# Four pipeline stages instead of three in the layer loop of a decoder block, with scores and values in halves

### What is the reference?

```python
for i in range(DEPTH):        # DEPTH = 6, DIM = 128, 16 heads of 64, window 32, DIM_INNER = 341
    x = attn_layer(shift_tokens(x), Wqkv[i], q_scale[i], k_scale[i], Wo[i]) + x
    x = ffn_layer(shift_tokens(x), ln_g[i], ln_b[i], W1[i], b1[i], W2[i], b2[i]) + x

def attn_layer(x, Wqkv, qs, ksc, Wo):
    q, k, v = heads(split(x @ Wqkv))
    q, k = l2norm(q) * qs, l2norm(k) * ksc
    q, k = rotary(q), rotary(k)                  # k with the inverse scale
    return local_attention(q, k, v) @ Wo         # softmax over own and previous window

def ffn_layer(x, g, bln, W1, b1, W2, b2):
    xn = (x - mu) / sqrt(var + 1e-5) * g + bln
    a, gate = split(xn @ W1 + b1)
    return a * gelu(gate) @ W2 + b2
```

### Which lines change?

- Four stages: in one iteration the units i, i-1, i-2 and i-3 are worked on. The feed-forward matmuls, gelu, gating, second feed-forward matmul and residual move to the fourth stage. The loop has n + 3 iterations instead of n + 2.
- The high and low parts of x have two buffers; those of the next unit are made near the end of an iteration.
- The 128 small matmuls of scores and those of values are issued in two halves of 64, with projections between them.
- The three feed-forward matmul pairs all use one bank, one after another, each after the gating of the one before.
- The transpose of the first tile's attention output moves to the iteration after its values. The third transpose of q and k is copied out at the end of its own iteration.
- The tenth projection stands between the halves of the second tile's scores.
- GpSimd interleaves the normalising of one unit's second tile with the adds of the next unit's first tile.
- w_o has a load and a semaphore of its own, issued ahead of the others, as soon as the layer before has made its last output projection; the wait for the other feed-forward weights is now at the transpose back of the layer norm.
- ScalarE's order is changed to follow (not shown in the diff below): exp of tile 1 of unit i-2 and the first gelu of unit i-3 stand at the start of the iteration, the third gelu and then exp of tile 0 of unit i-1 in its middle.

```diff
@@ -119,8 +119,8 @@
     scales = sb("qk_scales", [P, 2, 2, DH])
     base = sb("rotary_base", [P, 2, 2, NT, DH])
     tab = sb("rotary_tables", [P, 2, 2, NT, DH])
-    xh = sb("xs_hi", [P, T], F32R)
-    xl = sb("xs_lo", [P, T], F32R)
+    xh = [sb(f"xs_hi{p}", [P, T], F32R) for p in range(2)]
+    xl = [sb(f"xs_lo{p}", [P, T], F32R) for p in range(2)]
     sq = sb("squares", [P, 2, CH])
     tc = sb("times_cos", [P, 2, CH])
@@ -151,7 +151,6 @@
     maskb = sb("window_mask", [P, NT, DH], BF16)
     Dk, C, A, Bk, E = bank[0:2], bank[2], bank[3:5], bank[5:7], bank[7]
@@ -162,7 +161,8 @@
     wdma = [cnt(f"wqkv_chunk_loaded{c}", 16) for c in range(NCH)]
     whi = cnt("wqkv_hi", NCH)
     wlo = cnt("wqkv_lo", NCH)
-    fdma = cnt("ffn_weights_loaded", 16 * 11)
+    odma = cnt("w_o_loaded", 16)
+    fdma = cnt("ffn_weights_loaded", 16 * 10)
     sdma = cnt("qk_scales_loaded", 16 * 6)
@@ -222,14 +222,14 @@
         n = L * B
-        for i in range(n + 2):
+        for i in range(n + 3):
             l, j = divmod(i, B)
-            on = (i < n, 1 <= i <= n, 2 <= i)
+            on = (i < n, 1 <= i <= n, 2 <= i <= n + 1, 3 <= i)
             if on[0] and j == 0:
                 layer_start(l)
             new = l if on[0] and j == 0 else None
             ffn = l if on[0] and j == 2 else None
-            body(i, j, i % 2, on, l == 0, new, ffn)
+            body(i, j, i % 2, on, new, ffn)
     def nothing(l):
@@ -250,13 +250,17 @@
                     dst = dst.rearrange("k (g d) -> k g d", d=DH)
                 sp.dma_start(dst, src).then_inc(wdma[c].sem, 16)
+            def load_wo(l):
+
+                sp.wait_ge(wo_done.sem, wo_done.at(l * B, 0))
+                sp.dma_start(wo[:, :, :], wo_d[l].rearrange("(g p) n -> p g n", p=P)).then_inc(odma.sem, 16)
+
             def load_ffn(l):
                 sp.wait_ge(w2_done.sem, w2_done.at(l * B, 0))
                 sp.sem_inc(passed, 1)
                 sp.wait_ge(fin.sem, fin.at(l * B, 0))
                 s = fdma.sem
-                sp.dma_start(wo[:, :, :], wo_d[l].rearrange("(g p) n -> p g n", p=P)).then_inc(s, 16)
                 sp.dma_start(w1[:, :], w1_d[l]).then_inc(s, 16)
                 sp.dma_start(w2[:, 0:2, :], w2_d[l, 0:256, :].rearrange("(k p) n -> p k n", p=P)).then_inc(s, 16)
-                body(l * B + 1)
-                load_ffn(l)
-                if l + 1 < L:
-                    load_first_chunks(l + 1)
-                    load_scales(l + 1)
-                for j in range(2, B - 1):
-                    body(l * B + j)
-                u = l * B + B - 1
-                spread_v(u, u % 2, 0)
-                if l + 1 < L:
-                    load_last_chunks(l + 1)
-                spread_v(u, u % 2, 1)
+                for j in range(B):
+                    u = l * B + j
+                    if j == 2:
+                        load_wo(l)
+                    spread_v(u, u % 2, 0)
+                    if j == 2:
+                        load_ffn(l)
+                        if l + 1 < L:
+                            load_first_chunks(l + 1)
+                            load_scales(l + 1)
+                    if j == B - 1 and l + 1 < L:
+                        load_last_chunks(l + 1)
+                    spread_v(u, u % 2, 1)
@@ -413,23 +413,23 @@
                 pool.wait_ge(ln_eps.sem, ln_eps.at(u, 1))
                 nc.gpsimd.tensor_tensor(rv[:, :, 0], mv[:, :, 1], lnh[:, :], ALU.pow).then_inc(ln_root.sem, 1)
-            def body(i, j, p, on, layer0, new, ffn):
-                s1, s2, s3 = on
+            def body(i, j, p, on, new, ffn):
+                s1, s2, s3, s4 = on
                 if s2:
                     inv_norms(i - 1, 1)
-                    for f in range(4, 8):
-                        norm(i - 1, f)
-                if s1:
-                    for f in range(4):
+                for f in range(4):
+                    if s2:
+                        norm(i - 1, 4 + f)
+                    if s1:
                         add(i, f)
+                if s1:
                     inv_norms(i, 0)
-                if s3:
-                    ln_rstd(i - 2)
-                if s1:
                     for f in range(4):
                         norm(i, f)
                     for f in range(4, 8):
                         add(i, f)
+                if s3:
+                    ln_rstd(i - 2)
             units(body, tables)
@@ -446,11 +446,11 @@
                 act.wait_ge(proj.sem, proj.at(l * B - 1, NCH + c + 1))
                 nc.scalar.activation(wh[:, c, :], wst[:, c % STAGE, :], ACT.Copy).then_inc(whi.sem, 1)
-            def x_hi(u, j, layer0):
-                if not layer0:
-                    act.wait_ge(fin.sem, fin.at(u - B, 2))
-                act.wait_ge(proj.sem, proj.at(u, 0))
-                nc.scalar.activation(xh[:, :], XT[:, j, 0:T], ACT.Copy).then_inc(xs_hi.sem, 1)
+            def x_hi(u):
+                j = u % B
+                act.wait_ge(fin.sem, fin.at(u - B, 2))
+                act.wait_ge(proj.sem, proj.at(u - 1, 0))
+                nc.scalar.activation(xh[u % 2][:, :], XT[:, j, 0:T], ACT.Copy).then_inc(xs_hi.sem, 1)
             def square(u, k):
...
                 pe.wait_ge(kept.sem, kept.at(u, f))
                 for g in range(4):
                     mm = nc.tensor.transpose(C[:, g * P:(g + 1) * P], U[:, t, c, g * P:(g + 1) * P], ident[:, :])
                 mm.then_inc(turned.sem, 1)
-            def scores(u, p, t):
-                pe.wait_ge(kept.sem, kept.at(u, 4 * (t + 1)))
-                pe.wait_ge(shifted.sem, shifted.at(u, 2 * t))
-                for a in range(2):
-                    nc.tensor.matmul(A[a][:, :], identb[:, :], maskb[:, t, :].unsqueeze(1).broadcast_to([P, G, DH]),
-                                     start=True, stop=False, skip_group_check=True)
-                for g in range(G):
+            def scores(u, p, t, half):
+                if half == 0:
+                    pe.wait_ge(kept.sem, kept.at(u, 4 * (t + 1)))
+                    pe.wait_ge(shifted.sem, shifted.at(u, 2 * t))
+                    for a in range(2):
+                        nc.tensor.matmul(A[a][:, :], identb[:, :], maskb[:, t, :].unsqueeze(1).broadcast_to([P, G, DH]),
+                                         start=True, stop=False, skip_group_check=True)
+                for g in range(4 * half, 4 * half + 4):
                     for w in range(QW):
...
@@ -644,13 +644,14 @@
                                              prob[t][:, 4 * h + g, :, :].rearrange("p a d -> p (a d)"), ident[:, :])
                 mm.then_inc(p_turned.sem, 1)
-            def values(u, p, t):
-                pe.wait_ge(p_kept.sem, p_kept.at(u, 2 * t + 2))
-                pe.wait_ge(v_spread[0].sem, v_spread[0].at(u, 16 * 16))
-                if t:
-                    pe.wait_ge(v_spread[1].sem, v_spread[1].at(u, 16 * 14))
-                pe.sem_inc(passed, 1)
-                for g in range(G):
+            def values(u, p, t, half):
+                if half == 0:
+                    pe.wait_ge(p_kept.sem, p_kept.at(u, 2 * t + 2))
+                    pe.wait_ge(v_spread[0].sem, v_spread[0].at(u, 16 * 16))
+                    if t:
+                        pe.wait_ge(v_spread[1].sem, v_spread[1].at(u, 16 * 14))
+                    pe.sem_inc(passed, 1)
+                for g in range(4 * half, 4 * half + 4):
                     for w in range(QW):
...
@@ -684,22 +685,22 @@
                     mm = nc.tensor.transpose(E[:, t * P:(t + 1) * P], xs[:, t * P:(t + 1) * P], ident[:, :])
                 mm.then_inc(lna.sem, 1)
-            def ln_back(u):
+            def ln_back(u, ffn):
+                if ffn is not None:
+                    pe.wait_ge(fdma.sem, fdma.at(ffn, 16 * 10))
                 pe.wait_ge(xn_made.sem, xn_made.at(u, 2))
                 for t in range(NT):
                     mm = nc.tensor.transpose(E[:, t * P:(t + 1) * P], xn[:, t, :], ident[:, :])
                 mm.then_inc(lnb.sem, 1)
-            def hidden(u, k, turned_unit):
+            def hidden(u, k):
                 o, m = FK[k]
                 if k == 0:
                     pe.wait_ge(xnT_kept.sem, xnT_kept.at(u, 1))
-                elif k == 1:
-                    pe.wait_ge(kept.sem, kept.at(turned_unit, 8))
                 else:
-                    pe.wait_ge(hact.sem, hact.at(u, 1))
-                nc.tensor.matmul(HB[k][0:m, 0:T], w1[:, o:o + m], xnT[:, :], start=True, stop=True)
-                nc.tensor.matmul(HB[k][0:m, T:2 * T], w1[:, FI + o:FI + o + m], xnT[:, :], start=True, stop=True).then_inc(hid.sem, 1)
+                    pe.wait_ge(hact.sem, hact.at(u, k))
+                nc.tensor.matmul(E[0:m, 0:T], w1[:, o:o + m], xnT[:, :], start=True, stop=True)
+                nc.tensor.matmul(E[0:m, T:2 * T], w1[:, FI + o:FI + o + m], xnT[:, :], start=True, stop=True).then_inc(hid.sem, 1)
             def ffn_out(u):
                 pe.wait_ge(hact.sem, hact.at(u, 3))
```

(257 more changed lines are left out.)

31 lines of the change are left out of this document (14 added, 17 removed).

### What did one profiled run look like?

The page is one execution under the profiler, slowest core; times in us unless marked ns, Lnnn a source line. Parts: engine busy times, 40 slices in busy tenths (PEclk is TensorE's granted clock), DMA queues, the critical chain, the costliest instruction groups (busy, mean ns, idle before and its releaser), DMA issues. The chain is left out here.

```text
span 2288.7 us, 80547 instructions
## 1 busy us (share of the span) xinstructions
PE 1855.4 (81%) x32778; PEld 1405.4 (61%) x32778; DVE 1675.8 (73%) x3371; ACT 1233.5 (54%) x2229; POOL 1325.2 (58%) x2356
## 2 busy tenths in 40 slices
PE   2257777479898888888888888888889888888986
PEld 1114455357676676767676766776667766766774
DVE  4455656477888878788778787878887788877774
ACT  1203455345666656565556665666665566655663
POOL 0000000386777777777677777767776777776770
PEclk9657888699999999999999999999999999999998
DMA  1001000132222232222322223222222222232220
GB/s 29 10 0 28 15 14 0 48 83 70 54 59 61 54 98 58 59 63 56 88 59 55 56 61 92 57 56 54 64 72 76 58 54 61 56 76 51 61 56 25
DMA packets 121210, 122.70 MB, mean 54 GB/s; under 512 B 54342, under 2 KB 70932, under 8 KB 120852
## 3 DMA queue, kind: packets, MB, share of 16 engines
q1 hardware_dynamic: 120852, 117.67, 20.6%
HBM read 22.14 MB, written 1.05 MB: 10 GB/s over the span
## 5 line engine op out<-in xcount | busy, mean ns | idle before, releaser
L378 POOL TENSOR_TENSOR rotated<-times_cos,times_sin 128x512 f32<-128x512 f32 x384 | 490.2, 1282 | 279.3 <-DVE times_sin L814 278.3
L459 ACT ACTIVATE squares<-bank 128x512 f32<-128x512 f32 x384 | 229.7, 598 | 422.5 <-PE bank L606 408.6
L386 POOL TENSOR_TENSOR rotated<-rotated,inv_norm 128x512 f32<-128x512 f32 x384 | 391.2, 1051 | 3.9
L604 PE MATMUL bank<-w_hi,xs_hi 128*128 128x512 f32 x576 | 294.6, 512 | 94.4 <-DVE xs_lo L800 72.4
L811 DVE TENSOR_TENSOR times_cos<-bank,rotary_tables 128x512 f32<-128x512 f32 x384 | 261.5, 681 | 115.0 <-ACT squares L459 88.2
L814 DVE TENSOR_TENSOR times_sin<-bank,rotary_tables 128x512 f32<-128x512 f32 x384 | 261.4, 681 | 0.0
L816 DVE TENSOR_REDUCE sum_squares<-squares 128x8 f32<-128x512 f32 x384 | 259.5, 676 | 0.0
L657 PE MATMUL bank<-v_windows,probT 64*32 64x64 f32 x12288 | 167.9, 225 | 94.5 <-issue 93.6
L344 POOL MEMSET three_halves<- 128x32 f32 x1 | 0.1, 125 | 421.2 <-POOLq L1271 421.2
L615 PE MATMUL bank<-ident,rotated 128*128 128x128 f32 x1536 | 234.8, 276 | 5.4 <-ACT qT L477 1.1
L605 PE MATMUL bank<-w_lo,xs_hi 128*128 128x512 f32 x576 | 231.2, 401 | 0.0
(11 more groups left out here) (235 smaller groups left out, 3808.8 us busy)
## 6 DMA issues: line engine op xcount, KB each, us to landing
v_windows<-v_tokens SPq DMA_DIRECT2D x1440, 64.0 KB
w_stage<-in_Wqkv_dram SPq DMA_DIRECT2D x36, 256.0 KB, 3.6
w_o<-in_Wo_dram SPq DMA_DIRECT2D x6, 512.0 KB
ctx_tok<-in_ctx_dram SPq DMA_DIRECT2D x8, 256.0 KB, 2.8
w<-in_W_dram SPq DMA_DIRECT2D x6, 341.0 KB
x_tok<-in_x_dram SPq DMA_DIRECT2D x8, 128.0 KB, 2.7
mask_rows<-in_mask_dram SPq DMA_DIRECT2D x8, 128.0 KB, 3.0
out_dram<-y_tok SPq DMA_DIRECT2D x8, 128.0 KB, 1.8
```

Of the source, the lines that this page charges most:

```text
L378: nc.gpsimd.tensor_tensor(U[:, f // 4, f % 4, :], tc[:, f % 2, :], ts[:, f % 2, :], ALU.add).then_inc(added.sem, 1)
L386: nc.gpsimd.tensor_tensor(v, v, r, ALU.mult).then_inc(scaled.sem, 1)
L604: nc.tensor.matmul(out, xh[:, tok], wh[:, c, :], start=True, stop=False)
```

### How long did it take before?

| what | value |
| --- | --- |
| median time of 3 runs | 2282.32 us |
| profiled execution: its own time | 2290.49 us |
| profiled execution: span | 2288.7 us |
| PE (TensorE matmul) busy | 1855.4 us (81%) |
| DVE (VectorE) busy | 1675.8 us (73%) |
| POOL (GpSimd) busy | 1325.2 us (58%) |
| ACT (ScalarE) busy | 1233.5 us (54%) |
| mean granted TensorE clock | 0.945 of full speed |

### Did it help?

The kernel now needs 3.0% more time.

The changed kernel takes 2348.85 us (median of 4 runs, 2346.77 to 2349.51), the kernel before 2282.48 us (4 runs). The ratio is 1.0296, with a 95% interval from 1.0271 to 1.0321. The forecast was 2182 us: the change costs 66 us where it was to win 100.

A forecast was written before the change was run, and what follows sets the result against it. TensorE was taken to set the pace in the layer stage. Winning 2.2 us of its idle time per unit over 48 units, 106 us, less about 6 us at the end, gave 2282 - 100 = 2182 us, range 2105 to 2265 us.

The forecast's parts named there:

- what TensorE would be spared: TensorE's waits per unit: low part of x 1.3 us, gap inside the values 1.9, normalised output 0.6; together 3.8 us.
- not all will be kept ... 2.2 us won per unit: Layer stage: of 3.8 us, 2.2 us kept per unit, as little slack remains and fixed orders must mesh; 106 us over 48 units.
- that busy time stays the same: TensorE in the layer stage: the change takes away no work, busy share 33.0 us; only 4.7 us idle per unit winnable.
- The way to the other side: Hidden, gelu, gating on one bank stall TensorE 0.8 us three times a unit; about 2306 us; slower by over 0.5%: 0.12.
- 6 us for one more iteration at the end: End of the loop: one more short iteration costs about 6 us, taken off the 106 us won.
- instructions running out: TensorE's gap inside the values, 1.9 us a unit, read as this; halves with projections between should remove most.

### Why was the prediction wrong?

**The main cause.** The changed kernel takes 2348.9 us because in every iteration TensorE stops for 2.8 us before the projection with index 5, and runs at half its clock for some us after it. That projection writes the PSUM buffer that held projection 3, so VectorE must first be through with rotary step 3 (`rotate(i, 3)`, the products of projection 3 with cosine and sine). In the new VectorE order two maxima, two subtractions and a gating, 2.8 us together, stand ahead of that step. With rotary step 3 moved ahead of them, and nothing else changed, the kernel takes 2233.9 us, 2.3% less than the kernel before (2285.7 us beside it).

**The clock is the larger part of it.** Eight unused matmuls in the gap, which leave the start of projection 5 where it was (4.57 us after projection 4 in both), bring the granted clock from 0.95 to 1.00 and the time to 2273.8 us: 75 of the 115 us. The other 40 came only when the stop itself was gone, net of the smaller waits that appeared elsewhere. The Trainium skill tells of the same mechanism ("TensorE: Matmul & The Clock Gate", section "HAM oscillation — how this bites in real kernels"): a wait between bursts that recurs in each pass of a loop makes the engine start every pass at the lower clock. Its example has waits of 3 to 5 us for a DMA. Here the waits are shorter, 2.8 us for VectorE, and went with it all the same: in the iteration of the profile that was looked at, the granted clock is 0.50 from 2 to 5 us behind the wait, and where the wait is filled it is 1.00 from 1100 to 1400 us.

**Right: what TensorE would be spared.** The prediction took three waits from TensorE, 3.8 us per iteration: for the low part of x, inside the values, and for the normalised output. In the changed kernel the first two are gone (33.8 and 51.5 us per 1000 us, now none) and the third fell from 15.3 to 4.1 us. With rotary step 3 moved ahead the whole change is worth 52 us (2233.9 against 2285.7); what the two buffers for x and the halves give of that was not measured one by one.

**Wrong: "not all will be kept ... 2.2 us won per unit".** The step that failed is the allowance for how the engines' fixed orders mesh. I counted a loss of 1.6 us from slack in the busy shares (TensorE at 34, VectorE at 30, GpSimd at 27 us per unit) and did not follow the new VectorE order past the projection buffers. The named waits of TensorE changed places: those inside the values, for the low part of x, for the normalised output and for a weight load were 51.5 + 33.8 + 15.3 + 8.1 us in 26.5 iterations, 4.1 us each, and 0.2 us of them remain; the wait for the sine products went from 4.1 us in 26.5 iterations to 82.9 us in 25.7, 3.1 us more each; small new waits for GpSimd, for ScalarE and for the input of the layer norm (11.5, 6.4 and 7.8 us) make up the rest, 1.0 us each iteration. Over a stretch of 300 us TensorE was busy for 262.05 us before and 265.69 us after, so of an iteration of 37.7 us it was idle for 4.8, and of one of 39.0 us for 4.5. Nearly nothing was won in idle time.

**Wrong: that busy time stays the same.** The sum held TensorE's work fixed at 33.0 us and knew only idle time to be won or lost. It grew from 32.9 us (262.05 / 300 of 37.7) to 34.5 us (265.69 / 300 of 39.0), 1.6 us for the same matmuls, at a clock of 0.95 instead of 0.99. With the stop filled by unused matmuls the kernel's own work took 32.6 us again. A stop makes the work behind it longer too. The kernel before had as much idle time in sum, but in several pieces per iteration: two of about 1.0 us inside the values (51.5 us in 53), one of 1.3 us for the low part of x (33.8 us in 26), one of 0.6 us; its clock was 0.99. In the changed kernel most of the same idle time stands in one piece of 2.8 us. That this piece brings the clock down is shown by filling it; whether the small matmuls on either side of it matter too was not tested.

**The way to the other side was named wrongly.** The prediction put slower at 0.12 and expected, in that case, that the feed-forward chain on one bank would stall TensorE three times per iteration. In the changed kernel TensorE has no wait for a gating in the list; it appears, 1.4 us per iteration, only when rotary step 3 is moved ahead of it. What stalled was the pair of projection buffers; the change left the pair as it was and reordered the VectorE work that frees it.

**Wrong, and smaller: 6 us for one more iteration at the end.** From the last projection to the end of the kernel it takes 83.7 us instead of 66.7, so the fourth stage costs 17 us there and not 6. It costs this in the kernel with rotary step 3 moved as well (83.0 us).

**Even mended, the gain is half of the forecast.** With rotary step 3 moved the kernel wins 52 us, not 100. In the middle of the loop, from 1000 to 2000 us, an iteration takes 36.0 us, 1.7 less than before; over all 48 units the projections take 1716.2 us instead of 1785.3, 1.4 less each, where the sum had 2.2. Of these 69 us 16 go at the end. The second gating's wait (1.4 us), waits for the copy of k (19.8 us in 27.75 iterations, 0.7 us each) and the sine products (0.5 us) are what the meshing costs there.

**The lesser causes.** Squaring chunk 6 ahead of the exponential alone gives 2322.6 us, 26 less than the changed kernel, with the 2.9 us stop still there. Both halves of the values ahead of projection 5 give 2280.0 us, 69 less, with a stop of 2.2 us. These gains overlap with that of rotary step 3 and are not to be added; no kernel that ran had two of them.

**What stays open.** That the gaps inside the values were instructions running out was read from the rows and not tested. Halves make them fewer and do not rule them out: per 1000 us there are none in the changed kernel, 4.8 us in 8 places (the longest 1.4 us) with rotary step 3 moved, and 12.0 us in 7 places (the longest 2.8 us) with both halves of the second tile's values in one run. Why the extra iteration at the end costs 17 us was not followed. How the 40 us of the stop divide between the later start of everything behind it and the crossed wait was not separated.

### What carries over to other kernels?

When an order of work is rewritten by hand, follow each small ring of buffers around the loop: for a pair of projection buffers, ask of the engine that frees them what now stands ahead of the freeing step, and put that step first. Count idle time by its pieces as well as by its sum, for a single stop of TensorE can cost more in the clock behind it than in itself (75 against 40 us here). A cheap test for that is to fill the stop with matmuls that nobody reads: if the kernel gets faster though the work behind the stop starts no sooner, the clock is the cost. And price the filling and draining of a pipeline from the trace before adding a stage: here one more stage cost 17 us at the end.

### What did the runs show of the hardware?

Additional TensorE work made a kernel faster: eight 128x512 bfloat16 matmuls per iteration, 1.90 us of them, took the time from 2348.9 to 2273.8 us. A stop of 2.8 us in each iteration went with a mean clock of 0.95 between 1100 and 1400 us; stops of 2.2 us with 0.96; with the stop cut to 1.0 us it was 1.00, and with 1.4 us on average, before the third feed-forward pair, 0.99. In that last kernel one such stop of 1.61 us, at 1225.63 us, was still followed by the half clock (0.68 between 1227 and 1230 us, and a pair of 1.15 us instead of 0.66), but most were not. And 128 matmuls of 64x64 issued in one run had gaps of about 1 us inside in the kernel before (51.5 us in 53 places), issued as 64 and 64 with a projection between they had none in the changed kernel, and 4.8 us in 8 places once rotary step 3 was moved.
